# The gate stage of a graph network as one pipeline over node tiles, with token lists in place of sorted rows

**Trace summary.** One profiled execution on the slowest core, in us unless ns is written; L12 is line 12 of the kernel. 1 busy time (PEld: TensorE's weight loads), 2 busy tenths in 40 slices (PEclk: granted clock), 3 DMA queues, 4 the chain that ended last, 5 costly groups with the idle time before them and its releaser, 6 DMA issues. The chain is left out here.

```text
span 3309.2 us, 62228 instructions
## 1 busy us (share of the span) xinstructions
PE 2562.3 (77%) x19043; PEld 2089.8 (63%) x19045; DVE 1980.5 (60%) x4013; ACT 1454.1 (44%) x3389; POOL 1319.2 (40%) x1360
## 2 busy tenths in 40 slices
PE   1999588778787878778886179999998705999783
PEld 1555467666676766666675169999986505888732
DVE  6777566666666667666664688888863531111147
ACT  0333244344443434343443399999973302333212
POOL 1000677777777777777773500000000062111160
PEclk8999588888888888888887589999998857999955
DMA  6455333333333333333346100000000026999731
GB/s 195 160 200 192 107 98 97 100 99 99 97 100 98 98 98 100 98 98 99 99 96 56 35 1 0 0 0 0 0 0 10 0 73 231 313 313 314 244 92 53
DMA packets 172478, 344.53 MB, mean 104 GB/s; under 512 B 26365, under 2 KB 114310, under 8 KB 168346
## 3 DMA queue, kind: packets, MB, share of 16 engines
q0 software_dynamic: 62448, 172.98, 19.9%
q1 hardware_dynamic: 92474, 153.42, 13.4%
q10 hardware_dynamic: 17520, 17.70, 1.6%
HBM read 268.15 MB, written 76.03 MB: 104 GB/s over the span
## 5 line engine op out<-in xcount | busy, mean ns | idle before, releaser
L677 POOL DMA_INDIRECT gat<-feature_table,gidx x1056 | 1078.0, 1021 | 344.1 <-issue 294.7
L994 PE MATMUL pacc<-gat,hot 128*128 128x261 f32 x2112 | 587.5, 435 | 1.8 <-DVE gat L838 1.8
L994 PEld LDWEIGHTS pacc<-gat,hot 128*128 128x128 f32 x2112 | 448.7, 220 | 81.1 <-DVE gat L838 2.1
L1396 PE MATMUL p_dense<-h_parts,adj 128*128 128x256 bf16 x3960 | 489.3, 273 | 1.3 <-ACT adj L1344 1.3
L1396 PEld LDWEIGHTS p_dense<-h_parts,adj 128*128 128x128 bf16 x3960 | 363.3, 98 | 39.7 <-ACT adj L1344 1.5
L1335 ACT ACTIVATE low_wide<-step_low 128x1024 bf16 (+1 forms) x352 | 372.9, 1060 | 3.8 <-DVEq L1318 3.8
L962 PE MATMUL per<-er,hott 128*128 x2112 | 285.3, 282 | 26.0 <-ACT hott L698 26.0
L962 PEld LDWEIGHTS per<-er,hott 128*128 128x128 f32 x2112 | 276.5, 202 | 37.5 <-issue 33.6
L1287 DVE TENSOR_TENSOR hot_low<-low_wide,iota_wide 128x1024 bf16<-128x1024 bf16 x352 | 241.3, 686 | 43.9 <-PE p_adj L1385 32.0
L710 ACT ACTIVATE gat<-gat,ex 128x64 f32<-128x64 f32 x1056 | 264.4, 335 | 0.0
L838 DVE TENSOR_TENSOR gat<-gat,ex 128x768 f32<-128x768 f32 x264 | 250.3, 962 | 1.9 <-ACT ex L734 0.3
(11 more groups left out here) (378 smaller groups left out, 4305.2 us busy)
## 6 DMA issues: line engine op xcount, KB each, us to landing
w<-in_L_gnn_w SPq DMA_DIRECT2D x176, 512.0 KB, 5.8
feature_table<-trow SPq DMA_DIRECT2D x30, 1040.0 KB, 3.9
expert_rows<-zero_row ACTq DMA_DIRECT2D x15, 1152.0 KB
gat<-feature_table,gidx POOLq DMA_INDIRECT x1056, 2.8
xb<-expert_rows SPq DMA_DIRECT2D x88, 128.0 KB, 3.0
expert_rows<-yb POOLq DMA_DIRECT2D x88, 128.0 KB, 5.3
x_sb<-in_x SPq DMA_DIRECT2D x1, 3712.0 KB
out<-x_sb SPq DMA_DIRECT2D x5, 640.0 KB
```

What stands on the lines that cost most here:

```text
L677: g.indirect_dma_start(gat[u][:, b, 0:FW], None, D.tab.rearrange("n (r f) -> (n r) f", f=FW), bass.IndirectOffsetOnAxis(ap=gidx[u][:, b:b ...
L994: last = t_.matmul(pacc[:, n % 2, 0:GW], hot[u][:, G * n + j, :], gat[u][:, G * n + j, 0:GW], start=(j == 0), stop=(j == G - 1))
L1396: last = t_.matmul(pd[:, u, 0:F], adj[u][:, hi, :], C.hp[:, hi, p, :], start=(hi == 0 and p == 0), stop=(hi == NHI - 1 and p == PARTS - 1))
```

**Timings so far.**

| | before |
|---|---|
| median of three runs | 3320.35 us (3317.34 to 3320.89) |
| the profiled execution: own time, span | 3310.92 us, 3309.2 us |
| PE, DVE, ACT, POOL busy, share of the span | 77%, 60%, 44%, 40% |
| norm phase | about 1828 to 1914 us |
| graph convolution | about 1914 to 2481 us |
| gate phase | 2481 to about 2754 us |
| expert phase, 88 tiles | 2754 to 3148 us |
| output phase | 3148 to 3309 us |

**Task.**

```python
x = (segment_sum(h[src], dst) * rsqrt(deg_in)[:, None]) @ W_gc + b_gc + feats @ W_res + b_res
logits = x @ Wg + bg                                  # [3750, 64]
vals, idx = jax.lax.top_k(logits, 2)
gates = softmax(vals)                                 # per token
# each expert takes its tokens in order, at most CAP = 1024
h1 = gelu(x[tokens of e] @ w1[e] + b1[e])             # w1[e]: 256 x 512
h2 = h1 @ w2[e] + b2[e]                               # w2[e]: 512 x 256
core = gates[:, 0] * h2 of first expert + gates[:, 1] * h2 of second expert
y = x + core
y = (y - mean(y, 0)) * rsqrt(var(y, 0) + 1e-5) * gamma + beta
out = layernorm(feats + y)
```

**Change tried.**

- Gate, products: the gate weights are multiplied by the layer weights once, in the norm phase, so that one product of 320 columns per tile gives both `x2` and the logits. The convolution now leaves its sum turned, so only `feats` is turned per tile.
- Gate, ranks: masks, ranks (a strict triangle on the batch plus a running count) and addresses are made in batches of five tiles inside the loop.
- Gate, lists: in place of rows of 1 KB, the indirect DMAs write the 4-byte token number into a list with 1024 places per expert. `x2` goes to HBM once, by five tiles, and the list is loaded into SBUF at the end.
- Experts: the first 64 tiles are the first 128 tokens of each expert, with no condition; further tiles follow under the condition. GpSimd gathers the 128 rows of a tile by the list, ScalarE issues the stores of the results. VectorE computes the gate array `gm` and the rows of the results at the head of this phase.
- The zeroing of the result buffer in the table phase covers only the further tiles.

```diff
@@ table_phase: zeroing, in the loop over tiles
-                act.dma_start(D.buf.rearrange("(t p m) f -> t p m f", p=P, m=ZR)[bass.ds(i, 1), :, :, :]
+                act.dma_start(D.y[NE * P:(NE + NXO) * P, :].rearrange("(t p m) f -> t p m f", p=P, m=NXO // (NT // 2))
...
@@ norm_phase: behind the transposes of the keys
+            pe.wait_ge(z_loaded, 16 * 8)
+            for q in range(2):
+                for r in range(4):
+                    last = nc.tensor.transpose(pt[:, q, r * P:(r + 1) * P], C.wz[:, r, q * P:(q + 1) * P],
+                                               C.ident[:, :])
+                last.then_inc(wt_turned, 1)
+            pe.wait_ge(wt_copied, 2)
+            pe.wait_ge(bcol_ready, 1)
+            for r in range(4):
+                for q in range(2):
+                    nc.tensor.matmul(pz[:, r * NE:(r + 1) * NE], wt[:, q, r, :], wg[:, q, :],
+                                     start=(q == 0), stop=(q == 1))
...
+            for q in range(2):
+                act.wait_ge(wt_turned, q + 1)
+                nc.scalar.activation(wt[:, q, :, :], pt[:, q, :].rearrange("p (r n) -> p r n", n=P),
+                                     ACT.Copy).then_inc(wt_copied, 1)
...
+            dve.wait_ge(wz_ready, 1)
+            v.tensor_copy(C.wz[:, :, F:F + NE], pz[:, 0:4 * NE].rearrange("p (r n) -> p r n", n=NE))
+            c.link(v.tensor_tensor(zf[:, F:F + NE], pz[0:3, 4 * NE:5 * NE], bgrow[:, :], ALU.add))
+            for j in range(3):
+                c.link(v.tensor_copy(zp[:, j, :], zf[:, :]))
+                if j < 2:
+                    c.link(v.tensor_tensor(zf[:, :], zf[:, :], zp[:, j, :], ALU.subtract))
...
@@ conv_phase
-                    last = t_.matmul(pc[:, u, j * F:(j + 1) * F], comb[u][:, j * P:(j + 1) * P], vout[u][:, :],
+                    last = t_.matmul(pc[:, u, j * 2 * P:(j + 1) * 2 * P], vout[u][:, j * P:(j + 1) * P], comb[u][:, :],
...
@@ gate_phase: SyncE
+            for b in range(NBT):
+                sp.wait_ge(z_read, TC * b + TC)
+                sp.dma_start(D.x2.rearrange("(t p) f -> p t f", p=P)[:, TC * b:TC * b + TC, :],
+                             C.x2[:, TC * b:TC * b + TC, :]).then_inc(x2_stored, 16)
+            sp.wait_ge(listed, 16 * 2 * NT)
+            sp.dma_start(C.tok[:, 0:NE * CAP // P], D.list.rearrange("(p n) o -> p (n o)", p=P)).then_inc(list_loaded, 16)
...
@@ gate_phase: GpSimd
-                    g.indirect_dma_start(D.buf, bass.IndirectOffsetOnAxis(ap=scat[:, k, t:t + 1], axis=0),
-                                         C.x2[:, t, :], None, bounds_check=NX * P - 1, oob_is_err=False
-                                         ).then_inc(scattered[n % NS].sem, 16)
+            for b in range(NBT):
+                g.wait_ge(slots_ready, b + 1)
+                for t in range(TC * b, TC * b + TC):
+                    for k in range(2):
+                        g.indirect_dma_start(D.list, bass.IndirectOffsetOnAxis(ap=adri[:, k, t:t + 1], axis=0),
+                                             tid[:, t:t + 1], None, bounds_check=NE * CAP - 1, oob_is_err=False
+                                             ).then_inc(listed, 16)
...
@@ gate_phase: VectorE
+            def take(t):
+                dve.wait_ge(xw_ready, t + 1)
+                dve.wait_ge(z_ready, t + 1)
+                deg = C.rdegi[:, t:t + 1]
+                v.scalar_tensor_tensor(C.x2[:, t, :], pm[:, t % 2, 0:F], deg, xw[t % 2][:, 0:F],
+                                       ALU.mult, ALU.add)
+                if t >= 2:
+                    dve.wait_ge(index_ready, t - 1)
+                v.scalar_tensor_tensor(logit[t % 2][:, :], pm[:, t % 2, F:F + NE], deg, xw[t % 2][:, F:F + NE],
+                                       ALU.mult, ALU.add).then_inc(z_read, 1)
...
+            def masks(b):
+                at = slice(TC * b, TC * b + TC)
...
+                for k in range(2):
+                    last = v.tensor_tensor(C.m[:, k, at, :], col(topf[:, k, at], NE), across(C.iota[:, 0:NE], TC),
+                                           ALU.is_equal)
+                c.link(last)
...
+                c.link(v.tensor_tensor(mb[:, at, :], C.m[:, 0, at, :], C.m[:, 1, at, :], ALU.add))
+                c.link(v.tensor_reduce(bsum[:, :], mb[:, at, :].rearrange("p t e -> p e t"), AX.X, ALU.add))
+                v.tensor_tensor(cum[:, b + 1, :], cum[:, b, :], bsum[:, :], ALU.add).then_inc(masks_ready, 1)
+            def slots(b):
+                at = slice(TC * b, TC * b + TC)
+                dve.wait_ge(ranks_ready, b + 1)
+                rank = pr[:, b % 2, 0:TC * NE].rearrange("p (t e) -> p t e", e=NE)
+                for k in range(2):
+                    last = v.tensor_tensor(tmp[b % 2][:, k, :, :], C.m[:, k, at, :], rank, ALU.mult)
+                c.link(last)
+                dve.sem_inc(ranks_read, 1)
+                c.link(v.tensor_reduce(rk[:, :, at], tmp[b % 2][:, :, :, :], AX.X, ALU.add))
...
+                v.tensor_scalar(adri[:, :, at], adr[:, :, at], float(NE * CAP), None, ALU.add
+                                ).then_inc(slots_ready, 1)
+            for t in range(NT):
+                take(t)
+                if t >= 1:
+                    pick(t - 1)
+                if t >= TC and t % TC == 1:
+                    masks(t // TC - 1)
+                if t >= TC and t % TC == 4:
+                    slots(t // TC - 1)
+            pick(NT - 1)
+            masks(NBT - 1)
...
+            slots(NBT - 1)
...
@@ gate_phase: TensorE
+                for q in range(2):
+                    t_.matmul(pw[:, t % 2, 0:F + NE], xt[t % 2][:, q, :], C.wz[:, 2 + q, :],
+                              start=(q == 0), stop=False)
+                t_.matmul(pw[:, t % 2, 0:F + NE], onesb[0:3, :], C.zb[:, :], start=False, stop=True
+                          ).then_inc(w_ready, 1)
+                if t >= 2:
+                    pe.wait_ge(z_read, t - 1)
+                for q in range(2):
+                    last = t_.matmul(pm[:, t % 2, 0:F + NE], acct[:, q, t * P:(t + 1) * P], C.wz[:, q, :],
+                                     start=(q == 0), stop=(q == 1))
+                last.then_inc(z_ready, 1)
+            def ranks(b):
+                pe.wait_ge(masks_ready, b + 1)
+                if b >= 2:
+                    pe.wait_ge(ranks_read, b - 1)
+                t_.matmul(pr[:, b % 2, 0:TC * NE], tri[:, :],
+                          mb[:, TC * b:TC * b + TC, :].rearrange("p t e -> p (t e)"), start=True, stop=False)
+                for j in range(TC - 1):
+                    t_.matmul(pr[:, b % 2, (j + 1) * NE:TC * NE].rearrange("p (t e) -> p t e", e=NE), onesb[:, :],
+                              across(mb[:, TC * b + j, :], TC - 1 - j), start=False, stop=False)
...
@@ expert_phase: every engine
+        def groups(eng, body):
+            used = eng.value_load(C.used[0:1, 0:1], min_val=0, max_val=NXO)
+            body(0, 0)
+            with eng.Fori(0, NS - 1) as i:
+                body(i + 1, 0)
+            with eng.Fori(0, NO) as i:
+                with eng.If(used > XG * i):
+                    body(i, NS)
...
@@ expert_phase: GpSimd
+                    g.wait_ge(x_turned, t + 1)
+                    g.tensor_copy(gi[u][:, :], C.tok[:, bass.ds(at, 1)]).then_inc(gi_ready, 1)
+                    g.wait_ge(gi_ready, t + 1)
+                    g.nop(nofuse=True)
+                    g.indirect_dma_start(xb[u][:, :], None, D.x2,
+                                         bass.IndirectOffsetOnAxis(ap=gi[u][:, 0:1], axis=0)
+                                         ).then_inc(x_loaded[u].sem, 16)
...
@@ expert_phase: ScalarE
+                def store(u):
+                    t = XG * (i + base) + u
+                    act.wait_ge(y_copied, t + 3)
+                    act.dma_start(rows[bass.ds(t, 1), :, :].rearrange("o p f -> (o p) f"), yb[u][:, :]
+                                  ).then_inc(y_stored[u], 16)
...
@@ expert_phase: VectorE, ahead of the loop
+            c.link(v.tensor_tensor(C.gm[:, :, :], C.m[:, 0, :, :], col(C.gate[:, 0, :], NE), ALU.mult))
+            c.link(v.tensor_tensor(gtmp[:, :, :], C.m[:, 1, :, :], col(C.gate[:, 1, :], NE), ALU.mult))
+            c.link(v.tensor_tensor(C.gm[:, :, :], C.gm[:, :, :], gtmp[:, :, :], ALU.add))
+            for k in range(2):
+                c.link(v.tensor_tensor(gtmp[:, :, :], C.m[:, k, :, :], across(C.toff[:, :], NT), ALU.mult))
+                c.link(v.tensor_reduce(far[:, k, :], gtmp[:, :, :], AX.X, ALU.add))
...
```

More of the change, by code:

```diff
@@ L1145, in _ @@
                 last.then_inc(k_turned, 1)
+            pe.wait_ge(z_loaded, 16 * 8)
[11 more added lines that the diff above has]
+            for q in range(2):
+                last = nc.tensor.matmul(pz[0:3, 4 * NE:5 * NE], bcol[:, 0, q:q + 1].to_broadcast([P, 3]),
+                                        wg[:, q, :], start=(q == 0), stop=(q == 1))
+            last.then_inc(wz_ready, 1)
         @block.scalar
@@ L1461, in gate_phase @@
```

(157 more changed lines are left out.)

517 lines of the change are left out of this document (252 added, 265 removed).

**Predicted.** Expert loop stays bound by TensorE, busy 46.39 of 50 us, beside 312 GB/s. Gate stretch 157 against 281 us saves 124, norm adds about 5, experts give 3 back: net -122, so 3198 us, 8 in 10 between 3172 and 3226.

**After the run.** The kernel now needs 4.3% less time.

The kernel after takes 3176.49 us, the median of four runs (3169.23 to 3180.17), against 3320.56 us before (the median of four runs with the three named above): a ratio of 0.957 (95% interval 0.955 to 0.959), 144 us less. The profiled execution of after took 3177.2 us.

A forecast was written before the change was run, and what follows sets the result against it.

The forecast's parts named there:

- Tiles: Gate phase: TensorE with VectorE close behind takes 3.05 us a tile, 92 us in all after 4 us of start-up.
- Writes: Gate phase: list writes keep GpSimd's price, mostly hide under the tiles, 30 us follow; last write at 126 instead of 263.
- From the last write to the hidden layer: End of gate phase to first hidden matmul: list load and VectorE passes added, weights load meanwhile; 31 us against 18 before.
- The seven VectorE passes: Ahead of the first expert tile's copy: seven passes over 1920 elements at 2.16 us plus small ones, 17 us.
- Norm phase: Norm stage: two ScalarE copies and a chain of small VectorE operations at its end add about 5 us.
- The expert stage: Expert loop: tile count, bytes and bound stay; loops without conditions and less zeroing give perhaps 3 us back.
- The sum: Whole kernel: gate stretch 124 us saved, norm about 5 more, experts perhaps 3 back; net -122 us.
- The risk named: Expert loop: gathers land late beside saturated weight loads, 1.5 us on each of 88 tiles, 132 us, for 3330; slower 0.03.

**Why the prediction was right, and what it missed.**

**The outcome.** The kernel became 144 us faster (3320.56 to 3176.49), for the reason forecast: the writes and ranks that ran behind the tiles of the gate phase now run under them. The stretch from the start of the gate phase to the first matmul of the experts' hidden layer (below: the first hidden matmul) fell from 281.0 to 151.3 us. With the writes alone held back until all addresses were there, it took 209.8 us, so their overlap is worth 58.5 us. With masks and ranks put back behind the tiles, which delays the writes as well, it took 199.6 us. The two figures overlap and must not be added. The other 71 us (281.0 less 209.8) are by the traces the shorter tiles (129.2 to 95.6 us, with TensorE busy for 127.4 and 91.2 of them), the rank work that no longer stands alone (43.1 us before, some 13 us after the last tile now) and a start without weight loads (9.4 to 0.9), 5 us of writes, less 7 us behind the last write. None of these was tried alone.

**Tiles: right, 4 us short.** Forecast 3.05 us each and 92 in all; measured 95.6 us, 3.19 each. TensorE's work was as forecast, 91.2 us or 3.04 a tile, though the product of 320 columns alone took 2.7 us by its rows against the 2.5 that scaling by columns gave. The 4 us are its waits for VectorE's masks ahead of the rank matmuls of five batches, 4.3 us in all, which the forecast did not count. With masks and ranks moved behind the tiles, the last product ended 87.2 us after the phase's start and not at 96.5.

**Writes: right, and closer than the terms.** The forecast took the price of GpSimd's indirect write as independent of what it moves, and put the last write at 126 us after the phase's start. It came at 126.2. That it is this close is luck: the start took 0.9 us and not 4, the tiles 95.6 and not 92, the way from there to the last write 29.7 and not 30. The price was right by what it rests on: issued back to back, the writes of 4 bytes per partition took 1.29 us each, as rows of 1 KB do in their steady stretch. The 5 us more of the old writes are five that took 1.86 to 2.73 us beside VectorE's passes with two inputs, and not the size of what they moved. What the list gave is an early start. In the old kernel a row's place in the packed buffer needed the token counts of all experts, so no write could start before the last tile; with 1024 fixed places per expert it needs only the tokens so far. This is read from the code: full rows written to fixed places were not tried.

**From the last write to the hidden layer: mechanism right, size off.** Forecast 31 us, measured 25.0. The seven VectorE passes, for the array of gates and for the further tiles, sat with small ones ahead of the first copy of an expert tile for 17.6 us, forecast as 17. The end of the gate phase was over-priced: 31 less 17 leaves 14 us from the last write to the first pass, list load and all, and it took 6.8. Leaving the seven passes out won 9.2 us and not their 15, since the first tile then waits for its gather. The old kernel ran three such passes, for the gates, beside its writes, where they stretched three of these by 0.9 us each and held up nothing else. The Trainium skill, in "SBUF — State Buffer" (section "Who interferes with whom"), has a VectorE instruction with two SBUF inputs contend with a GpSimd instruction that reads SBUF. The trace agrees: GpSimd's copy of a tile's list took 1.42 us beside such a pass and 0.18 without.

**Norm phase: right.** Forecast +5, for two ScalarE copies and a chain of small VectorE operations at its end; measured +5.5, of which the chain is 4.2.

**The expert stage: the step that failed.** The forecast had the loop keep its bound and gave 3 us for loops without conditions and less zeroing. The stretch from the first hidden matmul to the output phase got 26.3 us shorter. The term was mis-sized because one row behind the busy shares was not read: a table load of 1283 ns in each of the 22 groups of the old loop. Taking these loads out of the old kernel, and nothing else, made its stretch 16.3 us shorter, and its loop then ran from first hidden matmul to last result in 352.5 us, against 351.8 after the whole change. Putting 15 of them back into the new kernel cost 14.0 us. So the loop ran faster because ScalarE's table loads were gone, and conditions, queues and the store wait were not what held it. The Trainium skill, in "ScalarE: Activation LUTs" (section "What ACT_TABLE_LOAD costs"), gives about 1283 ns for the load, as this trace has it, and about 1380 ns of drain with it; the 0.93 us that a load cost the whole loop here is less than either, so a part of it was hidden. In "ScalarE activation tables: per-element evaluation and per-set limits" (section "Table sets in the compiler and the runtime") it has the back end place loads per block. That agrees with what the two edits did: a loop entered behind a group taken out ahead of it had no load in its body. The last 9.2 us of the 26.3 are the end of the phase, 17.0 to 7.8 us from the last copy to the output phase. Nine groups skipped by their condition were 5.7 us of it, by the old kernel run without them; by the traces they are now skipped by ScalarE beside its stores and no longer by GpSimd behind them, which was argued and not tried. The last 3.5 us stay open.

**The sum.** Forecast 122 us less, measured 144. From the norm phase on the terms measured are +5.5, +0.6, -129.7 and -26.3, against +5, 0, -124 and -3 forecast. They add up to 150 us in the two profiled executions, which differ by 134 in all; the stretch ahead of the norm phase, which the forecast left out, took back 16 there (see the last section).

**The risk named: did not come.** The forecast's way to a slower kernel was a gather that lands late on each of 88 tiles, for 132 us. TensorE is busy for 48.1 of 50 us in the new loop, above the 46.4 of the old one, beside DMA engines that are busy for 0.98 of the time.

**What to carry to other kernels.**

Where an engine issues indirect writes at a fixed price each, count them (here 60 x 1.29 us) and ask when the first one could start; making their addresses in batches under other work was worth 48 us here, and moving 4 bytes in place of 1 KB nothing. In a loop whose bound engine has a small gap in each turn, look at what the engine ahead of it does at the head of a turn: a table load of 1.28 us there cost the loop 0.8 to 0.9 us in each turn, and one group peeled off ahead of the loop removed it. Size the neighbouring phases from their own rows too, as a rewrite of their loops can change what the compiler puts into them.

**What the runs showed of the hardware that was not expected.**

The 1742 us ahead of the norm phase are nearly the same code in all kernels, and yet that phase started at 1826.1, 1842.1 and 1845.8 us in three profiled runs. The same window of the three kernels (before, after, after with the table load put back) shows it (length, busy PE, PEld, DVE, ACT, POOL with counts, granted clock, DMA share, GB/s):

```profile
84.00:1826.00 1742.00, 1410.54 (x8794) 1109.27 (x8794) 1137.88 (x2332) 694.59 (x1999) 1087.30 (x1100) 0.86 0.40 109
```

```profile
84.00:1826.00 1742.00, 1421.23 (x8746) 1118.29 (x8746) 1128.88 (x2317) 688.93 (x1973) 1103.76 (x1100) 0.85 0.39 103
```

```profile
84.00:1826.00 1742.00, 1441.19 (x8725) 1134.45 (x8725) 1126.63 (x2308) 689.55 (x1972) 1107.53 (x1100) 0.84 0.38 103
```

TensorE was busy for 1410.5, 1421.2 and 1441.2 us there, at a mean granted clock of 0.86, 0.85 and 0.84 of full speed, a mix of its two levels (1.2 and 2.4 GHz) that came out differently. In all, the three profiled kernels with the old code reached the norm phase at 1826 to 1828 us, the five with the new code at 1827 to 1846. The ranges touch, so the 16.0 us by which the profiled kernel after reached it later than the one before are not shown to be the change's; that a few microseconds of it are, through the smaller zeroing or the placement of data, is not ruled out either. These differences are as large as the effects of the expert stage, and are why the effects were read from the lengths of their own stretches.

GpSimd's indirect DMAs, 0.98 us each in their steady stretches, took 1.86 to 2.73 us beside VectorE passes with two inputs in SBUF in the kernel before and 2.23 us in the kernel after; beside a reduction, with one input, they took 0.97.

An empty turn of a conditional group cost 0.63 us, nine of them 5.7 us of the old kernel.
